# A transformer layer on 8 cores: the first layer norm with tokens on partitions, and TensorE on zeros until the first block is normalised

## The chip, the cores and the metric

One Trainium2 chip, all 8 cores. Each core takes 1024 of the 8192 tokens through the whole layer, with no traffic between cores. The metric is device time in microseconds (us) of the slowest core; lower is better.

## What is computed

The reference, cut to its last lines and to what feeds them:

```python
def _layernorm(x, axis=-1, eps=1e-5):
    m = jnp.mean(x, axis=axis, keepdims=True)
    v = jnp.var(x, axis=axis, keepdims=True)
    return (x - m) / jnp.sqrt(v + eps)
...
x = x + _L0_attn_ref(_layernorm(x), Wq, Wk, Wv, Wo, bo, lq1, lq2, lk1, lk2)
x = x + _L0_ffn_ref(_layernorm(x), w_gate, w_up, w_down)
```

`_L0_attn_ref` makes q, k and v with three 2048 x 2048 products, lets the 16 heads of each single token attend to one another (a difference of two softmaxes weighted by lambda), normalises each head by its root mean square and applies Wo. `_L0_ffn_ref` is silu(gate) times up, two kept of each four, times down, with an inner width of 8192.

## The kernel before, in words

**Tiling.** A core's tokens are two halves of 512, each half four token blocks of 128 (b = 0 to 7). The products of the layer are a list of dense blocks (`BLOCKS`, n counts them): in each, 16 matmuls of 128 x 512 in bf16 add up over the 2048 inputs into one PSUM bank `pd`, three banks in turn. n = 0 to 15 are v of the first half (kind "v": block n is token block n % 4 against 512 columns of Wv, which take four weight tiles of 512 KB), n = 16 to 31 q and n = 32 to 47 k of the first half; q, k and v of the second half start at n = 48, then come Wo and the feed-forward part. The order is written out by hand, engine by engine. A dense block waits until ScalarE or VectorE has emptied the bank of block n - 3 (`emptied`).

**Weights.** They come through 8 slots `ws` on SyncE's queue, in order; a slot is filled again when the last block that reads it is done (`tile_in`, L252 to L256). At the start SyncE's queue holds, in this order: constants, ones, x block 0, tile 0, x block 1, tile 1, x block 2, tile 2, x block 3, tile 3, tiles 4 to 7, x blocks 4 and 5 (L258 to L268). Of x each block is 1024 KB, and has features on partitions, as the dense products need their input.

**The first layer norm** (`ln1_...`) therefore sums over partitions, which TensorE does. For each token block VectorE casts x to bf16 (`ln1_cast`, L547), ScalarE squares it (L440), TensorE multiplies both by ones, 16 matmuls of 128 x 128 for the mean (L333) and 16 for the mean square (L336); VectorE and ScalarE make the variance and the reciprocal root (L556, L446 to L452), VectorE subtracts (L557) and scales (L561) into `act`. For blocks 0 to 3 this is the start of the program: TensorE runs the sums of blocks 0 and 1, then dense block 0, the sums of 2, dense block 1, the sums of 3, and dense blocks 2, 3, ... Dense block n (n < 4) waits for `l1_ap`, n + 1 (L390). For token blocks 4 to 7 the norm is laid between the q blocks at `LN1_AT` (n = 17, 20, 25, 28), with the sums on TensorE behind n = 18, 21, 26 and 29. x blocks 0 to 3 stay in `x1A` and serve later as the residual; blocks 4 and 5 use two buffers `xsb`, which GpSimd's queue fills again for 6 and 7 (L293).

**ScalarE** evicts v blocks (L499, `vtk`) and q and k blocks (L510); **GpSimd** stores v to DRAM (L288).

Of the kernel before, what the change touches and what calls it, by code (L numbers as in the profile page):

```python
# [8 lines left out]
F32 = mybir.dt.float32  # L9
# [24 lines left out]
C_BO, C_PM, C_EPS, C_RMS, C_LQ = 0, 16, 18, 19, 24  # L34
# [69 lines left out]
def build_program():  # L104
# [3 lines left out]
    x_d = nc.dram_tensor("x", [8, 128, NCH * 128], F32, kind="ExternalInput").ap()  # L108
    wq_d = nc.dram_tensor("wq", [NCH, 128, DIM], BF16, kind="ExternalInput").ap()
# [7 lines left out]
    ones_d = nc.dram_tensor("ones", [128, 256], BF16, kind="ExternalInput").ap()  # L117
# [24 lines left out]
    xbb = [place("xbb%d" % k, 2048, BF16, at=at_b + 4096 * k) for k in range(2)]  # L142
    sqb = [place("sqb%d" % k, 2048, BF16, at=at_b + 8192 + 4096 * k) for k in range(2)]
    m2a = [place("m2a%d" % k, 128, F32, at=at_b + 16384 + 512 * k) for k in range(2)]
    vra = [place("vra%d" % k, 128, F32, at=at_b + 18432 + 512 * k) for k in range(2)]
    rsa = [place("rsa%d" % k, 128, BF16, at=at_b + 20480 + 256 * k) for k in range(2)]
# [30 lines left out]
    ones = place("ones_s", 256, BF16)  # L177
# [4 lines left out]
    cm = place("cm", 4, F32)  # L182

# [5 lines left out]
    def sem(name):  # L189
# [4 lines left out]
    xr_in = sem("x_residual_in")  # L194
# [41 lines left out]
    def ln1_banks(b):  # L236
        if b % 2 == 0:
            return lg[:, 0:128], lg[:, 512:640]
        return po[0][:, 0:128], pm[:, 0:128]
# [4 lines left out]
    eps_col = cst[:, C_EPS:C_EPS + 1]  # L244
    rms_col = cst[:, C_RMS:C_RMS + 1]

    with nc.Block("main") as blk:
# [3 lines left out]
        def _(e):  # L251
# [27 lines left out]
        def _(e):  # L279
            for k in range(2):  # L280
                e.memset(bd[k][:, :], 0.0).then_inc(a_bd, 1)
            stored = 0
            for n, (kind, hf, i) in enumerate(BLOCKS):
# [6 lines left out]
                for b in (6, 7):  # L290
                    if n == LN1_AT[b] - 4:
                        e.wait_ge(l1_ap, b - 1)
                        e.dma_start(xs_of(b), x_d[b]).then_inc(x_in[b], 16)  # L293
                for u in range(16):
                    if n == BASE[u] - 2:
# [10 lines left out]
                        if u >= 2:  # L306
# [16 lines left out]
        def _(e):  # L323
            def ln1_sums(b):
                mean, ex2 = ln1_banks(b)
                if b == 0:
                    e.wait_ge(c_in, 32)
                e.wait_ge(l1_cast, b + 1)
                e.wait_ge(l1_sq, b + 1)
                if b >= 2:  # L330
                    e.wait_ge(l1_ap, b - 1)
                for c in range(NCH):
                    e.matmul(mean, ones[:, 0:128], xbb[b % 2][:, 128 * c:128 * (c + 1)],  # L333
                             start=(c == 0), stop=(c == NCH - 1))
# [495 lines left out]
```

## Time and profile before

| | us |
|---|---|
| median of 3 runs | 1846.75 (1846.57 to 1846.91) |
| the profiled execution's own time | 1846.9 |
| its span, slowest core (core 0) | 1845.3 |
| spans of the eight cores | 1843.5 to 1845.3 |
| TensorE busy in the slowest core | 1810.3 |
| VectorE busy | 711.7 |
| ScalarE busy | 363.0 |

The span runs from the first to the last instruction of the slowest core; the run's own time is 1.6 us longer. The timeline has a row for each run of like instructions on an engine: when the first starts, how long the row lasts, engine, line of the kernel, tiles written and read, and in brackets how long the engine was idle before and what ended that. TensorE's records sometimes lack one or two matmuls of a row. Matmuls are pipelined, so a row's duration holds the tail of the last one, and starts of rows are closer than the durations.

### The profile page before, as it was taken

How to read it: one execution, taken by the hardware profiler on the slowest of the kernel's cores; microseconds unless marked ns; L12 is line 12 of the kernel's file. 1: busy time of each engine (PE TensorE's matmuls, PEld its weight loads, DVE VectorE, ACT ScalarE, POOL GpSimd, SP SyncE). 2: the span in 40 equal slices, each digit the busy share in tenths (PEclk: the TensorE clock that was granted, in tenths of full speed). 3: DMA queues.
4: the chain of work that ended last, by engine and by line, in shares of the span. 5: the costliest groups of instructions: out<-in, count | busy, mean ns of one | idle time of the engine just before them, and what ended most of it. 6: DMA issues, size and time to landing. Idle time of an engine off the chain costs nothing.

```text
span 1845.3 us, 25272 instructions; the slowest of 8 cores (1843.5 to 1845.3 us)
## 1 busy us (share of the span) xinstructions
PE 1810.3 (98%) x9461; PEld 844.3 (46%) x9640; DVE 711.7 (39%) x1068; ACT 363.0 (20%) x447; POOL 75.3 (4%) x124
## 2 busy tenths in 40 slices
PE   5999999999999999999999999999999999999999
PEld 3454444444444444444444444444444444444444
DVE  4030155354545453454243335443343143323411
ACT  3135566312322321221200001000000000000000
POOL 0100111002000000000000000100000000000000
PEclk9999999999999999999999999999999999999999
DMA  7564666456545445444744454644444444444445
GB/s 248 191 216 145 195 180 178 147 171 188 176 163 163 164 154 166 161 152 148 232 158 148 150 192 160 194 156 153 149 157 151 149 157 151 149 156 152 150 156 150
DMA packets 91221, 308.05 MB, mean 167 GB/s; under 512 B 10464, under 2 KB 18912, under 8 KB 89568
## 3 DMA queue, kind: packets, MB, share of 16 engines
q1 hardware_dynamic: 83328, 279.16, 46.8%
q0 software_dynamic: 7776, 27.27, 4.8%
q8 instruction: 80, 1.31, 0.3%
q14 instruction: 37, 0.30, 0.1%
HBM read 285.42 MB, written 12.58 MB: 161 GB/s over the span
## 4 chain that ended last, share of the span: by engine, by line
PE 96%; DVE 1%; DMA 1%; issue 1%; ACT 0%; SPq 0%; DVEq 0%; ACTq 0%
PE pd L411 88%; PE pd L401 6%; DMA ws<-wv 1%; PE lg L360 1%; PE po L371 0%; PE pm L379 0%; PE lg L333 0%; PE lg L336 0%; PE po L333 0%; PE pm L336 0%; ACT L474 0%; DVE xbb L557 0%; SPq L256 0%; SPq L264 0%; DVE mhl L668 0%
## 5 line engine op out<-in xcount | busy, mean ns | idle before, releaser
L411 PE MATMUL pd<-act,ws 128*128 128x512 bf16 x5507 | 1215.3, 379 | 8.1 <-issue 2.1
L411 PEld LDWEIGHTS pd<-act,ws 128*128 128x128 bf16 x5632 | 549.0, 98 | 656.6
L411 PE MATMUL pd<-hid,ws 128*128 128x512 bf16 x2006 | 442.7, 379 | 3.4 <-DVE x1A L737 0.7
L411 PEld LDWEIGHTS pd<-hid,ws 128*128 128x128 bf16 x2048 | 199.7, 98 | 242.6 <-issue 3.8
L727 DVE TENSOR_TENSOR hid<-gs,pd 128x512 bf16<-128x512 f32 x128 | 90.7, 708 | 481.1 <-PE pd L411 458.6
L524 ACT ACTIVATE gs<-pd 128x512 f32<-128x512 f32 x128 | 76.5, 598 | 768.9 <-PE pd L411 749.7
L401 PE MATMUL pd<-ws,act 128*128 128x512 bf16 x501 | 112.7, 381 | 6.3 <-DMA ws<-wv 4.5
L737 DVE TENSOR_TENSOR x1B<-x1B,pd 128x512 f32<-128x512 f32 x64 | 43.6, 687 | 152.2 <-PE pd L411 143.8
L737 DVE TENSOR_TENSOR x1A<-x1A,pd 128x512 f32<-128x512 f32 x64 | 44.2, 700 | 108.0 <-PE pd L411 105.1
L401 PEld LDWEIGHTS pd<-ws,act 128*128 128x128 bf16 x512 | 49.8, 98 | 65.4 <-issue 7.0
L645 DVE TENSOR_TENSOR act<-po,rso 128x512 bf16<-128x512 f32 x32 | 34.1, 1065 | 86.8 <-ACT rso L478 86.6
L610 DVE TENSOR_REDUCE amx<-lg 128x32 f32<-128x1024 f32 x16 | 19.8, 1240 | 71.2 <-PE lg L360 71.2
L524 ACT ACT_TABLE_LOAD x20 | 25.7, 1283 | 79.5 <-PE pd L411 76.6
L510 ACT ACTIVATE kB<-pd 128x512 bf16<-128x512 f32 x16 | 37.4, 2339 | 19.4 <-PE pd L411 19.4
L510 ACT ACTIVATE kA<-pd 128x512 bf16<-128x512 f32 x16 | 37.4, 2335 | 19.6 <-PE pd L411 19.6
L517 ACT ACTIVATE sq<-x1B 128x512 f32<-128x512 f32 x16 | 10.1, 632 | 125.7 <-DVE x1B L713 125.7
L499 ACT ACTIVATE vtk<-pd 128x512 bf16<-128x512 f32 x32 | 19.1, 596 | 74.9 <-PE pd L401 74.9
L556 DVE TENSOR_TENSOR vra<-lg,m2a 128x128 f32<-128x128 f32 x4 | 1.2, 292 | 78.1 <-ACT m2a L446 78.1
L470 ACT ACTIVATE sqo<-po 128x512 bf16<-128x512 f32 x32 | 20.2, 633 | 53.0 <-PE po L371 53.0
L464 ACT ACTIVATE ex<-lg 128x1024 bf16<-128x1024 f32 x16 | 16.4, 1025 | 69.9 <-DVE lg L614 69.8
L639 DVE STREAM_TRANSPOSE bd<-dm 32x256 bf16<-32x256 bf16 x64 | 27.9, 436 | 5.7 <-DVE dm L632 3.4
L474 ACT ACTIVATE pm<-pm,cst_s 128x512 f32<-128x512 f32 x32 | 25.3, 789 | 11.9 <-PE pm L379 11.8
(101 smaller groups left out, 767.7 us busy)
## 6 DMA issues: line engine op xcount, KB each, us to landing
ws<-wg SPq DMA_DIRECT2D x128, 512.0 KB, 3.4
ws<-wu SPq DMA_DIRECT2D x128, 512.0 KB, 3.4
ws<-wd SPq DMA_DIRECT2D x128, 512.0 KB, 3.4
ws<-wv SPq DMA_DIRECT2D x32, 512.0 KB, 4.2
ws<-wq SPq DMA_DIRECT2D x32, 512.0 KB, 4.5
ws<-wk SPq DMA_DIRECT2D x32, 512.0 KB, 3.4
ws<-wo SPq DMA_DIRECT2D x32, 512.0 KB, 3.8
x1A<-x SPq DMA_DIRECT2D x4, 1024.0 KB, 13.4
```

What stands on the lines that cost most here:

```text
L401: ins = e.matmul(bank[:, :], act[hf][:, tok:tok + 128], w_slot(w)[:, 512 * (c % 4):512 * (c % 4 + 1)], start=(c == 0), stop=(c == NCH - 1))
L411: ins = e.matmul(bank[:, :], w_slot(w)[:, 128 * c:128 * (c + 1)], rhs, start=(c == 0), stop=(c == NCH - 1))
L470: e.activation(sqo[:, :], po[k][:, :], AF.Square).then_inc(a_sq, 1)
L474: e.activation(pm[:, :], pm[:, :], AF.Ln, bias=eps_col).then_inc(a_log, 1)
L499: e.activation(vtk[evicted_v % 4][:, :], pd[n % 3][:, :], AF.Copy).then_inc(v_ev, 1)
L510: e.activation(dst, src, AF.Copy).then_inc(qk_ev, 1)
L524: e.activation(gs[gi % 2][:, :], pd[n % 3][:, :], AF.Silu).then_inc(silu, 1)
L610: e.tensor_reduce(amx[:, :], l3, AX.X, ALU.max).then_inc(a_mx, 1)
L639: e.transpose(bd[u % 2][rows, :].rearrange("p (g c) -> p g c", g=8)[:, :, 32 * tp:32 * tp + 32], dm[rows, :].rearrange("p (g c) -> p g c", ...
L645: e.tensor_tensor(act[u // 8][:, :].rearrange("p (h t) -> p h t", h=H)[:, :, t0:t0 + 32], po[k][:, :].rearrange("p (t h) -> p h t", h=H), ...
L727: e.tensor_tensor(hid_chunk(q, s), gs[gi % 2][:, :], bank[:, :], ALU.mult).then_inc(hid, 1)
L737: e.tensor_tensor(x1_chunk(hf, co), x1_chunk(hf, co), bank[:, :].rearrange("p (b t) -> p b t", b=4), ALU.add).then_inc(yad, 1)
```

## The change

A second copy of x, `xt`, comes with tokens on partitions. For each token block VectorE takes mean and variance along the row (`ln1_stats`: 4 bn_stats of 512 columns and a bn_aggr), ScalarE makes the reciprocal root of one column (`ln1_rstd`), and VectorE normalises in one instruction to bf16 (`ln1_norm`, tile `xn`). The result must then be transposed. Token blocks 0 to 3: TensorE transposes (`ln1_turn`, 16 of 128 x 128, two PSUM tiles of 8) and ScalarE evicts both (`ln1_evict`). Token blocks 4 to 7: a transposing DMA from ScalarE's queue (`ln1_turn_dma`) at n = 19, 22, 27 and 30. The sums over ones are gone everywhere.

The first four dense blocks are cut into pieces of 4 matmuls by weight tile (`first_values`) and interleaved with the transposes; dense block 3 uses `po[0]`, so that four banks are open. Ahead of all, TensorE multiplies zeros (28 matmuls of 128 x 512 of `bd[0]`, into `pm`, read by nobody). SyncE's queue: x block 0 in two halves comes first, then ones (now 96 KB, with an identity), x 1, tile 0, x 2, tile 1, x 3, tiles 2 and 3, the constants (140 KB), tiles 4 to 7 and x 4 and 5. Because `x1A` now holds x the other way round, GpSimd's queue reloads the residual of the first half (4 DMAs of 1024 KB) at n = 16. Epsilon is a memset.

```diff
+    def bank_of(n):
+        return po[0] if n == 3 else pd[n % 3]
+
+    def turned(b, k):
+
         if b % 2 == 0:
-            return lg[:, 0:128], lg[:, 512:640]
-        return po[0][:, 0:128], pm[:, 0:128]
+            return lg[:, 512 * k:512 * (k + 1)].bitcast(BF16)
+        return (po[1] if k == 0 else pm)[:, :].bitcast(BF16)
...
+            for k in range(2):
+                cols = slice(1024 * k, 1024 * (k + 1))
+                e.dma_start(xs_of(0)[:, cols], xt_d[0][:, cols]).then_inc((x_first, x_in[0])[k], 16)
+            e.dma_start(ones[:, :], ones_d).then_inc(o_in, 16)
+            e.dma_start(xs_of(1), xt_d[1]).then_inc(x_in[1], 16)
             for w in range(4):
                 tile_in(w)
-                if w < 3:
-                    e.dma_start(xs_of(w + 1), x_d[w + 1]).then_inc(x_in[w + 1], 16)
+                if w < 2:
+                    e.dma_start(xs_of(w + 2), xt_d[w + 2]).then_inc(x_in[w + 2], 16)
+            e.dma_start(cst[:, :], cst_d).then_inc(c_in, 16)
...
+            e.memset(epst[:, :], EPS).then_inc(c_set, 1)
...
+                if n == AT["q", 0, 0]:
+                    e.wait_ge(l1_nrm, 4)
+                    for b in range(4):
+                        e.dma_start(x1[0][:, 2048 * b:2048 * (b + 1)], x_d[b]).then_inc(xr_in[0], 16)
...
+            def ln1_turn(b):
+
+                e.wait_ge(l1_nrm, b + 1)
+                for k in range(2):
+                    if b >= 2:
+                        e.wait_ge(l1_ev, 2 * (b - 2) + k + 1)
+                    for c in range(8):
+                        at = 128 * (8 * k + c)
+                        ins = e.transpose(turned(b, k)[:, 128 * c:128 * (c + 1)], xn[b % 2][:, at:at + 128],
+                                          ones[:, 256:384])
+                    ins.then_inc(l1_pt, 1)
+
+            def first_values(n, pieces):
+
+                for k in pieces:
+                    e.wait_ge(l1_ev, 2 * n + 1 + k // 2)
+                    e.wait_ge(w_in[k], 16)
+                    for c in range(4 * k, 4 * k + 4):
+                        tok = HALF * c + 128 * n
+                        ins = e.matmul(bank_of(n)[:, :], act[0][:, tok:tok + 128], ws[k][:, 512 * (c % 4):512 * (c % 4 + 1)],
+                                       start=(c == 0), stop=(c == NCH - 1))
+                    if k == 3:
+                        ins.then_inc(blk_mm, 1)
...
-            ln1_sums(0)
-            ln1_sums(1)
-            for n in range(NB):
+            e.wait_ge(a_bd, 1)
+            for _ in range(28):
+                e.matmul(pm[:, :], bd[0][:, 0:128], bd[0][:, 0:512], start=True, stop=True)
+            e.wait_ge(o_in, 16)
+            ln1_turn(0)
+            first_values(0, (0,))
+            ln1_turn(1)
+            first_values(0, (1,))
+            first_values(1, (0, 1))
+            ln1_turn(2)
+            for n in range(2):
+                first_values(n, (2,))
+            first_values(2, (0, 1, 2))
+            first_values(0, (3,))
+            ln1_turn(3)
+            for n in (1, 2):
+                first_values(n, (3,))
+            first_values(3, range(4))
+            for n in range(4, NB):
                 dense(n)
-                if n < 2:
-                    ln1_sums(n + 2)
-                for b in (4, 5, 6, 7):
-                    if n == LN1_AT[b] + 1:
-                        ln1_sums(b)
...
+            def ln1_rstd(b):
+                e.wait_ge(l1_mv, b + 1)
                 if b >= 2:
-                    e.wait_ge(l1_mm, b - 1)
-                e.activation(sqb[b % 2][:, :], xs_of(b), AF.Square).then_inc(l1_sq, 1)
-
-            def ln1_rstd(b):
-                e.wait_ge(l1_mm, b + 1)
-                if b >= 2:
-                    e.wait_ge(l1_var, b - 1)
-                e.activation(m2a[b % 2][:, :], ln1_banks(b)[0], AF.Square).then_inc(l1_m2, 1)
-                e.wait_ge(l1_var, b + 1)
-                e.activation(vra[b % 2][:, :], vra[b % 2][:, :], AF.Ln, bias=eps_col).then_inc(l1_log, 1)
+                    e.wait_ge(l1_nrm, b - 1)
+                e.activation(lrs[b % 2][:, :], lmv[b % 2][:, 1:2], AF.Ln, bias=eps_col).then_inc(l1_log, 1)
                 e.wait_ge(l1_log, b + 1)
-                if b >= 2:
-                    e.wait_ge(l1_ap, b - 1)
-                e.activation(rsa[b % 2][:, :], vra[b % 2][:, :], AF.Exp, scale=-0.5).then_inc(l1_rs, 1)
+                e.activation(lrs[b % 2][:, :], lrs[b % 2][:, :], AF.Exp, scale=-0.5).then_inc(l1_rs, 1)
+
+            def ln1_evict(b):
+                for k in range(2):
+                    e.wait_ge(l1_pt, 2 * b + k + 1)
+                    e.activation(act_block(b)[:, 8 * k:8 * (k + 1)],
+                                 turned(b, k).rearrange("p (c t) -> p c t", c=8), AF.Copy).then_inc(l1_ev, 1)
+
+            def ln1_turn_dma(b):
+                e.wait_ge(l1_nrm, b + 1)
+                e.dma_start_transpose(act_block(b), xn[b % 2][:, :]).then_inc(l1_in[b], 16)
...
+            e.activation(first[:, :], epst[:, :], AF.Ln)
+            for b in range(4):
+                ln1_rstd(b)
+                ln1_evict(b)
...
-                    if n == LN1_AT[b]:
-                        ln1_square(b)
+                    if n == LN1_AT[b] + 1:
+                        ln1_rstd(b)
                     if n == LN1_AT[b] + 2:
-                        ln1_rstd(b)
...
+            def ln1_stats(b):
+                if b == 0:
+                    e.wait_ge(x_first, 16)
+                else:
+                    e.wait_ge(x_in[b], 16)
                 if b >= 2:
                     e.wait_ge(l1_rs, b - 1)
-                e.tensor_tensor(vra[b % 2][:, :], ex2, m2a[b % 2][:, :], ALU.subtract).then_inc(l1_var, 1)
-                e.tensor_tensor(tc, xs, mean.unsqueeze(1).to_broadcast([128, NCH, 128]), ALU.subtract
-                                ).then_inc(l1_cen, 1)
-                e.wait_ge(l1_cen, b + 1)
+                for k in range(4):
+                    if b == 0 and k == 2:
+                        e.wait_ge(x_in[0], 16)
+                    e.bn_stats(lst[b % 2][:, 6 * k:6 * k + 6], xs_of(b)[:, 512 * k:512 * (k + 1)]).then_inc(l1_st, 1)
+                e.wait_ge(l1_st, 4 * (b + 1))
+                e.bn_aggr(lmv[b % 2][:, :], lst[b % 2][:, :]).then_inc(l1_mv, 1)
+
+            def ln1_norm(b):
+                e.wait_ge(l1_mv, b + 1)
                 e.wait_ge(l1_rs, b + 1)
-                e.tensor_tensor(act_block(b), tc, rsa[b % 2][:, :].unsqueeze(1).to_broadcast([128, NCH, 128]),
-                                ALU.mult).then_inc(l1_ap, 1)
+                if b in (2, 3, 4, 5):
+                    e.wait_ge(l1_pt, 2 * (b - 1) if b < 4 else 8)
+                if b >= 6:
+                    e.wait_ge(l1_in[b - 2], 16)
+                e.tensor_scalar(xn[b % 2][:, :], xs_of(b), lmv[b % 2][:, 0:1], lrs[b % 2][:, :],
+                                ALU.subtract, ALU.mult).then_inc(l1_nrm, 1)
...
-                        ln1_cast(b)
-                    if n == LN1_AT[b] + 2:
-                        ln1_apply(b)
+                        ln1_stats(b)
+                    if n == LN1_AT[b] + 1:
+                        ln1_norm(b)
```

How the order of instructions moves, at the places of which the prediction speaks. TensorE at the start of the program before (`ws0` to `ws3` are the first four weight tiles, `pd0` to `pd2` the banks; every row of `act0` reads normalised input):

```order
L333 MATMUL lg<-xbb0_53,ones_s_109 128x128 x16
L336 MATMUL lg<-sqb0_55,ones_s_109 128x128 x16
L333 MATMUL po0<-xbb1_54,ones_s_109 128x128 x16
L336 MATMUL pm<-sqb1_56,ones_s_109 128x128 x16
L401 MATMUL pd0<-ws0_65,act0_43 128x512 x4
L401 MATMUL pd0<-ws1_66,act0_43 128x512 x4
L401 MATMUL pd0<-ws2_67,act0_43 128x512 x4
L401 MATMUL pd0<-ws3_68,act0_43 128x512 x4
L333 MATMUL lg<-xbb0_53,ones_s_109 128x128 x16
L336 MATMUL lg<-sqb0_55,ones_s_109 128x128 x16
L401 MATMUL pd1<-ws0_65,act0_43 128x512 x4
L401 MATMUL pd1<-ws1_66,act0_43 128x512 x4
```

TensorE with the change, from the transposes of token block 2, whose rows go to `lg`, or to `po1` and `pm`, on:

```order
L359 MATMUL pd0<-ws2_65,act0_43 128x512 x4
L359 MATMUL pd1<-ws2_65,act0_43 128x512 x4
L359 MATMUL pd2<-ws0_63,act0_43 128x512 x4
L359 MATMUL pd2<-ws1_64,act0_43 128x512 x4
L359 MATMUL pd2<-ws2_65,act0_43 128x512 x4
L359 MATMUL pd0<-ws3_66,act0_43 128x512 x4
L348 MATMUL po1<-ones_s_107,xn1_54 128x128 x8
L348 MATMUL pm<-ones_s_107,xn1_54 128x128 x8
L359 MATMUL pd1<-ws3_66,act0_43 128x512 x4
L359 MATMUL pd2<-ws3_66,act0_43 128x512 x4
L359 MATMUL po0<-ws0_63,act0_43 128x512 x4
L359 MATMUL po0<-ws1_64,act0_43 128x512 x4
```

Where a dense block ran its four weight tiles through before the next sums, the pieces that need tile `ws2` or `ws3` now stand behind all those that need `ws0` and `ws1` only, and of the norm TensorE has 16 transposes a block instead of 32 products.

ScalarE around q blocks 16 to 21 before (`sqb`, `m2a`, `vra` and `rsa` are the norm of token block 4, then 5):

```order
L510 ACTIVATE qA<-pd 128x2x256 [waits block_matmuls] x2
L440 ACTIVATE sqb_55<-xsb_79 128x2048 [waits x_in4,ln1_sums]
L510 ACTIVATE qA<-pd 128x2x256 [waits block_matmuls] x2
L446 ACTIVATE m2a_57<-lg 128x128 [waits ln1_sums,ln1_var]
L448 ACTIVATE vra_59<-vra_59,cst_s 128x128 [waits ln1_var]
L452 ACTIVATE rsa_61<-vra_59 128x128 [waits ln1_log,ln1_applied]
L510 ACTIVATE qA<-pd 128x2x256 [waits block_matmuls]
L440 ACTIVATE sqb_56<-xsb_80 128x2048 [waits x_in5,ln1_sums]
L510 ACTIVATE qA<-pd 128x2x256 [waits block_matmuls] x2
```

and with the change:

```order
L538 ACTIVATE qA<-pd 128x2x256 [waits block_matmuls] x3
L474 ACTIVATE lrs_59<-lmv_57,epst 128x1 [waits ln1_mean_var,ln1_normed]
L476 ACTIVATE lrs_59<-lrs_59 128x1 [waits ln1_log]
L538 ACTIVATE qA<-pd 128x2x256 [waits block_matmuls]
L486 DMA_TRANSPOSE act_44<-xn_53 128x16x128 [waits ln1_normed]
L538 ACTIVATE qA<-pd 128x2x256 [waits block_matmuls] x2
L474 ACTIVATE lrs_60<-lmv_58,epst 128x1 [waits ln1_mean_var,ln1_normed]
L476 ACTIVATE lrs_60<-lrs_60 128x1 [waits ln1_log]
L538 ACTIVATE qA<-pd 128x2x256 [waits block_matmuls]
L486 DMA_TRANSPOSE act_44<-xn_54 128x16x128 [waits ln1_normed]
```

The squares and the mean's square are gone from ScalarE; in their place it issues the transposing DMA, in its own order between two q evictions, and behind a wait for VectorE's normalised block.

## Rows read from the trace of the kernel before

**Rows 1.** The page: span, busy time of engines, chain that ended last
```profile
span 1845.3 us, 25272 instructions; the slowest of 8 cores (1843.5 to 1845.3 us)
...
PE 1810.3 (98%) x9461; PEld 844.3 (46%) x9640; DVE 711.7 (39%) x1068; ACT 363.0 (20%) x447; POOL 75.3 (4%) x124
...
PE 96%; DVE 1%; DMA 1%; issue 1%; ACT 0%; SPq 0%; DVEq 0%; ACTq 0%
```

**Rows 2.** Timeline of core 0, 0 to 75 us
```profile
1.05 1.84 POOL L281 MEMSET bd<- 128x1024 bf16 x2 [0.35 <-POOLq L105]
...
9.37 1.23 DVE L547 CAST xbb<-x1A 128x2048 bf16<-128x2048 f32 x1 [9.37 <-DMA x1A<-x]
...
12.69 1.86 PE L333 MATMUL lg<-xbb,ones_s 128*128 128x128 bf16 x16 [12.69 <-ACT sqb L440]
...
14.72 1.23 DVE L547 CAST xbb<-x1A 128x2048 bf16<-128x2048 f32 x1 [4.13 <-DMA x1A<-x]
...
16.77 1.05 PE L333 MATMUL po<-xbb,ones_s 128*128 128x128 bf16 x16 [0.69 <-ACT sqb L440]
...
17.10 2.28 DVE L557 TENSOR_TENSOR xbb<-x1A,lg 128x2048 bf16<-128x2048 f32 x1
...
19.43 1.91 ACT L440 ACTIVATE sqb<-x1A 128x2048 bf16<-128x2048 f32 x1 [1.34 <-DMA x1A<-x]
...
21.25 2.54 PE L401 MATMUL pd<-ws,act 128*128 128x512 bf16 x11 [2.53 <-DMA ws<-wv]
...
24.55 1.91 ACT L440 ACTIVATE sqb<-x1A 128x2048 bf16<-128x2048 f32 x1 [1.25 <-DMA x1A<-x]
...
25.79 1.70 PE L401 MATMUL pd<-ws,act 128*128 128x512 bf16 x4 [2.00 <-DMA ws<-wv]
...
39.89 0.15 DVE L700 TENSOR_TENSOR lnl<-lex 128x1 f32<-128x1 f32 x1
...
40.23 35.12 PE L401 MATMUL pd<-ws,act 128*128 128x512 bf16 x159 [1.28 <-DVE act L561]
...
43.93 16.90 SPq L256 DMA_DIRECT2D ws<-wv  x8
```

**Rows 3.** Timeline of TensorE, core 3, 0 to 52 us
```profile
core 3 of [0, 1, 2, 3, 4, 5, 6, 7], span 1844.5 us
...
21.52 5.28 PE L401 MATMUL pd<-ws,act 128*128 128x512 bf16 x16 [2.12 <-DVE act L561]
...
38.56 13.76 PE L401 MATMUL pd<-ws,act 128*128 128x512 bf16 x63 [1.28 <-DVE act L561]
```

**Rows 4.** Core 0 in stretches: engines busy, granted clock, DMA share, GB/s
```profile
10.00:15.00 5.00, 2.31 (x23) 2.34 (x24) 0.87 (x2) 2.82 (x3) 0.00 (x0) 1.00 0.97 324
...
25.00:30.00 5.00, 4.21 (x35) 3.30 (x36) 2.13 (x2) 1.46 (x1) 0.00 (x0) 0.66 1.04 359
```

**Rows 5.** The page: two groups, busy us, mean ns of one
```profile
L610 DVE TENSOR_REDUCE amx<-lg 128x32 f32<-128x1024 f32 x16 | 19.8, 1240 | 71.2 <-PE lg L360 71.2
...
L464 ACT ACTIVATE ex<-lg 128x1024 bf16<-128x1024 f32 x16 | 16.4, 1025 | 69.9 <-DVE lg L614 69.8
```

**Rows 6.** Timeline of core 0, from 82 to 115 us
```profile
85.12 10.52 PE L411 MATMUL pd<-act,ws 128*128 128x512 bf16 x47
...
88.83 0.60 ACT L510 ACTIVATE qA<-pd 128x512 bf16<-128x512 f32 x1 [2.80 <-PE pd L411]
...
95.48 1.06 PE L333 MATMUL lg<-xbb,ones_s 128*128 128x128 bf16 x16
...
96.37 1.06 PE L336 MATMUL lg<-sqb,ones_s 128*128 128x128 bf16 x16
...
97.48 10.31 PE L411 MATMUL pd<-act,ws 128*128 128x512 bf16 x47
```

**Rows 7.** DMA issues, whole span: count, KB each, median us to landing
```profile
v<-vd POOLq DMA_DIRECT2D x16, 256.0 KB, 5.1
x1B<-x POOLq DMA_DIRECT2D x4, 1024.0 KB, 13.9
```

More of the change, by code:

```diff
@@ L108, in build_program @@
     x_d = nc.dram_tensor("x", [8, 128, NCH * 128], F32, kind="ExternalInput").ap()
+    xt_d = nc.dram_tensor("xt", [8, 128, DIM], F32, kind="ExternalInput").ap()
     wq_d = nc.dram_tensor("wq", [NCH, 128, DIM], BF16, kind="ExternalInput").ap()
@@ L116, in build_program @@
     cst_d = nc.dram_tensor("cst", [128, C_ALL], F32, kind="ExternalInput").ap()
-    ones_d = nc.dram_tensor("ones", [128, 256], BF16, kind="ExternalInput").ap()
+    ones_d = nc.dram_tensor("ones", [128, 384], BF16, kind="ExternalInput").ap()
     y_d = nc.dram_tensor("y", [2, NCH, 128, HALF], F32, kind="ExternalOutput").ap()
@@ L141, in build_program @@
     x1 = [place("x1A", NCH * HALF, F32), place("x1B", NCH * HALF, F32, at=at_b)]
[L142 to L146, printed above, removed]
+    xn = [place("xn%d" % k, 2048, BF16, at=at_b + 4096 * k) for k in range(2)]
+    lst = [place("lst%d" % k, 24, F32, at=at_b + 8192 + 128 * k) for k in range(2)]
+    lmv = [place("lmv%d" % k, 2, F32, at=at_b + 8448 + 32 * k) for k in range(2)]
+    lrs = [place("lrs%d" % k, 1, F32, at=at_b + 8512 + 32 * k) for k in range(2)]
     kd = [place("kd%d" % k, 2048, BF16) for k in range(2)]
@@ L176, in build_program @@
     cst = place("cst_s", C_ALL, F32)
-    ones = place("ones_s", 256, BF16)
+    ones = place("ones_s", 384, BF16)
     lpr = place("lpr", 128, F32)
@@ L182, in build_program @@
     cm = place("cm", 4, F32)
+    epst = place("epst", 1, F32)
+    first = place("first", 1, F32)
     pd = [stk.enter_context(nc.psum_tensor("pd%d" % k, [128, 512], F32)) for k in range(3)]
@@ L323, in _ @@
         def _(e):
[L324 to L329, printed above, removed]
-                if b >= 2:
[L331 to L334, printed above, removed]
-                for c in range(NCH):
-                    ins = e.matmul(ex2, ones[:, 0:128], sqb[b % 2][:, 128 * c:128 * (c + 1)],
-                                   start=(c == 0), stop=(c == NCH - 1))
-                ins.then_inc(l1_mm, 1)
+            def ln1_turn(b):
[18 more added lines that the diff above has]
+                        ins.then_inc(blk_mm, 1)
             def ln2_sums(hf):
@@ L388, in dense @@
                     e.wait_ge(a_ap, 16 * (hf + 1))
-                if kind in "vq" and (kind == "v" and i < 4 and hf == 0):
-                    e.wait_ge(l1_ap, i + 1)
-                if kind == "q" and i == 0:
-                    e.wait_ge(l1_ap, 4 * (hf + 1))
+                if kind == "q" and i == 0 and hf == 1:
+                    for b in range(4, 8):
+                        e.wait_ge(l1_in[b], 16)
                 if kind == "d" and i % 16 == 0:
@@ L683, in keep_two @@
                                        ALU.is_le, ALU.mult).then_inc(msk, 1)
-            e.wait_ge(c_in, 32)
-            ln1_cast(0)
-            ln1_cast(1)
+            for b in range(4):
+                ln1_stats(b)
+                ln1_norm(b)
+            e.wait_ge(c_in, 16)
             e.tensor_tensor(lpr[:, :], cst[:, C_LQ:C_LQ + 128], cst[:, C_LQ + 128:C_LQ + 256], ALU.mult
```

84 lines of the change are left out of this document (29 added, 55 removed).

## The prediction

> **What bounds the kernel now.** I read the page first: in the slowest core TensorE is busy for 1810.3 of 1845.3 us, and 96% of the chain that ended last is TensorE [rows 1]. So time comes only from TensorE's own work or from the 35 us in which it idles, and I looked for both where the change is. The timeline from 0 to 75 us [rows 2] shows the idle time: nothing until 12.69 us, then the sums, then waits for x, weights and VectorE, until block 3 starts at 40.23. From there TensorE runs without a gap: block 16 starts at 85.12 [rows 6], 13 blocks later, so a dense block takes 3.453 us and a matmul of 512 columns 0.216. Block 4 hence starts at 43.7 in core 0, and the row of SyncE's queue at 43.93, a tile that waits for block 3, agrees. In core 3 block 3 starts at 38.56 [rows 3], so block 4 at 42.0. What lies behind is the same: 1845.3 - 43.7 = 1801.6 in core 0, and 1844.5 - 42.0 = 1802.5 in core 3 [rows 3]. I count the start of block 4 and what lies behind it apart.
>
> **Term 1, the sums between the q blocks.** Sixteen sums start at 95.48 and the next sixteen at 96.37 [rows 6]: 0.89 us for 16, 1.79 for the 32 of a token block, in a stretch in which TensorE is the bound. Token blocks 4 to 7 lose them all, and a DMA transposes instead: 4 x 1.79 = **-7.2 us**. What was idle there before is nothing; so the whole is gained if nothing new is waited for (below).
>
> **Term 2, the start of block 4.** First when data land. Before, x blocks 1, 2 and 3 land at 14.72, 19.43 and 24.55, where VectorE's or ScalarE's waits for them end, and tile 3 at 25.79 [rows 2]. From one x to the next the queue has 1536 KB, in 4.7 and 5.1 us: 3.2 us for 1024 KB, and the DMA engines are 97% busy [rows 4]. Counting KB in the queue's order, x 1, 2, 3 and tile 3 ended at 2764, 4300, 5836 and 6348 before. With the change (x 0, ones, x 1, tile 0, x 2, tile 1, x 3, tile 2, tile 3) the ends are x 0 1024, x 1 2144, tile 0 2656, x 2 3680, tile 1 4192, x 3 5216, tile 2 5728, tile 3 6240. By the same line: x 0 8.7 us, x 1 12.8, tile 0 14.4, x 2 17.5, tile 1 19.1, x 3 22.6, **tile 2 24.2**, tile 3 25.4.
>
> Then VectorE, one token block after the other. Four bn_stats of 512 columns are not in this trace. Below stands a quarter of the cast of 2048 columns, 0.31 us each (1.23 in all [rows 2]); above, 0.62 from the reduction of 1024 columns in 1.24 [rows 5]. They are reductions of float32, so I take 0.62, 2.5 us for four. bn_aggr, Ln and Exp of a column or two and four hand-overs: a tiny VectorE instruction takes 0.15 (L700 [rows 2]), so some 0.9. The normalising instruction reads 2048 float32 and writes bf16, as the cast does (1.23); the subtraction with a second operand takes 2.28 [rows 2]. I take 1.23. Sum 4.6 us a token block, at most 5.7. So the norms end at 12.2, 17.4, 22.3 and 27.3 (each from the later of the block before and its x). Sixteen transposes are priced as sixteen sums of 128 columns, 0.9 us, and an eviction of 1024 columns as that of 1024 logits, 1.03 [rows 5].
>
> TensorE, from the order printed above: when tile 2 lands at 24.2, the transposes of token blocks 0 to 2 and the pieces of dense blocks 0 and 1 on tiles 0 and 1 are done; what is left is 8 matmuls, 12, 4, the last transposes, 8 and 16, together 48 x 0.216 + 0.9 = 11.3 us. The norm of block 3, done at 27.3, is wanted at 29.4, its first eviction, done by 31.0, at 32.1. So block 4 starts at **35.5**: the bound is tile 2, then TensorE. A VectorE at its dear end (norm of block 3 at about 31.6, eviction, then 3.5 us for dense block 3) gives 37.0; at its cheap end nothing, since tile 2 binds. Had tile 2 been there early, the last x would give 27.3 + 2 + 3.5 = 32.8, the low end.
>
> The zeros: their operand is set after one of the two memsets (1.84 us for both, from 1.05 on [rows 2]), so they start near 2.1. The first matmuls of the trace run at half pace, 16 in 1.86 us at 12.69 against 1.05 at 16.77 [rows 2]: 1.2 GHz, then 2.4 (the granted-clock column shows 1.00 for that stretch [rows 4]; I go by the pace). If the zeros are slow for as long, 4.1 us, they take 10 x 0.43 + 18 x 0.216 = 8.2 us and end at 10.3, before the first norm at 12.2; if they were slow throughout, 12.1 us, they end at 14.2, and only transposes that have time are late. I price them at nothing either way. What they can give is pace later: of the first dense blocks, core 0 has a stretch at 0.66 of the clock [rows 4], 16 matmuls of core 3 take 5.28 us where 3.62 is normal [rows 3].
>
> I add 0.6 us for the slowest of eight cores (before, they lay 0.7 us apart with core 0 another 1.3 behind). Term 2 for the slowest core: 36.1 - 43.7 = **-7.6 us**.
>
> **Edits that I price at nothing.** ScalarE loses four squares and more in the q stage. Its new transposing DMAs stand between q evictions, which take 0.60 us [rows 6] of each 3.45; with three banks TensorE waits for the eviction behind it only if an issue holds ScalarE for some 9 us. The wait for VectorE's norm in front of it is met, since VectorE is idle there. The reload of the residual goes on GpSimd's queue behind the v stores, 4096 KB more at about 78 us; SyncE's tiles need 512 KB each 3.45 us, 152 GB/s of about 330 [rows 4], and are fetched seven blocks ahead. The rest takes some 22 us (the same amount landed in 13.9 us in the median later on [rows 7]). Behind it on that queue stand x blocks 6 and 7: x 6 is asked for near 90 and lands near 107, while ScalarE waits for it only behind q block 26, at 116, and TensorE feels that from 121 on. If this cover of 14 us went, each further microsecond would cost one. The residual itself is needed at the first Wo block, over 100 us later. Wait for ones, epsilon and constants: they come early or are not yet wanted; the constants' 140 KB move behind tile 3, lambda being wanted only by the attention.
>
> **Sum.** 1846.9 - 7.2 - 7.6 = 1832.1 for the profiled execution; it stands 0.15 above the median of the runs, so **1832.0 us**, 0.8% faster.
>
> **Rivals.** (a) *The clock falls in the gaps.* Between 10 and 24 us TensorE still does only some 6 us of work (16 matmuls, 48 transposes) and waits for x and tiles, as it did before, and before it lost the clock just then [rows 3, 4]. One such loss in the last 11.3 us costs 16 matmuls x 0.216 = 3.5 us (by core 3's row 1.7), giving 1833.7 to 1835.5. For it: the same gaps; against it: the zeros make TensorE busy from 2 us on, and the gaps are shorter. The Trainium skill (TensorE: Matmul & The Clock Gate, HAM oscillation) says that a kernel which stops for its DMAs between bursts starts each burst slow again; by that rule this case holds, and the half-pace row of core 3 agrees with it. Together with VectorE's dear end it reaches 1837. Chance 0.2.
>
> (b) *The transposing DMA is slow*, the case on the other side. No such transfer is in the trace. Nearest is v from DRAM in pieces of 256 bytes, 256 KB in 5.1 us [rows 7]; 512 KB like it take 10. If it moved pieces of 32 bytes, eight times as many, 82 us each. All four must be done when q of the second half starts: block 48, at 35.5 + 44 x 3.453 = 187.4, and the first is issued near 91.5. So up to 24 us each (96 in all) they cost nothing; at 27.7 they have eaten the gain; at 82 TensorE stands for 4 x 58 = 232 us, 2064 in all. Low end: 256 KB from a queue that is free, 5.1 or less, nothing either. For it: no row shows the kind, and each output piece lies elsewhere. Against it: the nearest row is five times below the point that decides. The Trainium skill (Advanced Engine Details and Errata, X-Bar Transpose) says that transposing DMAs on trn2 are as fast as plain ones; by it one takes what a tile of 512 KB does, and nothing is lost. No run here shows it yet. Chance 0.06.
>
> (c) *The start does not come forward*: weights or x land later than my line says, since cores share the memory, and only term 1 is left with a few microseconds: 1835 to 1840. Against it: the same bytes, less 108 KB, in nearly the same order. Chance 0.05.
>
> **How the numbers follow.** Forecast 0.69, (a) 0.2, (b) 0.06, (c) 0.05. The range: low end 32.8 instead of 35.5 and the slowest-core addition left out, 1828.7; high end the top of (a), 1837. Beyond lie (b), most of (c) and what my prices miss. A measurement of this kernel tells 0.2% (3.7 us) from no change. Faster by more: forecast, (a) and (c), 0.94, less 0.02 for costs that I don't see: 0.92. Within 0.2%: 0.03, these and the part of (b) near 27 us. Slower: 0.05, the rest of (b).
>
> **What would show it.** In the changed profile: zeros from near 2 us to near 10; VectorE's norm rows 4.6 us apart in cost; block 4 at 35 to 37 in all cores; no TensorE row of the norm after that, and 3.45 us a block through the q stage without a wait; the transposing DMAs landing in under 24 us. The forecast is wrong if TensorE's waits name ScalarE or a DMA between 75 and 190 us, if block 4 starts behind 39, or if a 128 x 512 row at half pace stands behind 24 us.

## The result

The changed kernel takes 1850.0 us (median of 17 runs), the kernel before 1847.25 beside it: ratio 1.0017, 95% interval 1.001 to 1.0024, so **0.17% slower**. The forecast was 1832.0 (range 1828.7 to 1837.0). Disturbed runs, in which one die ran far behind, are left out of every ratio and range here, and do not move these medians by more than 0.3 us. The profiled execution took 1850.02 us; the page is that of core 6.

```profile
span 1848.5 us, 25129 instructions; the slowest of 8 cores (1844.1 to 1848.5 us)
...
PE 1822.0 (99%) x9476; PEld 836.2 (45%) x9476; DVE 704.9 (38%) x1084; ACT 351.7 (19%) x440; POOL 77.1 (4%) x129
...
q10 hardware_dynamic: 8320, 2.10, 0.5%
...
PE 95%; ACTq 1%; DVE 1%; DMA 1%; ACT 0%; issue 0%; SPq 0%; POOL 0%; DVEq 0%; POOLq 0%
```

ACTq, ScalarE's issuing of DMAs, is in the chain now, and q10 is its queue: 8320 packets for 2.10 MB, 252 bytes each. The rest is told in core 0, which the rows of before show too (its span went from 1845.3 to 1847.9). Here are TensorE's rows of the first 60 us, against [rows 2]:

```profile
2.19 8.82 PE L440 MATMUL pm<-bd 128*128 128x512 bf16 x28 [2.19 <-POOL bd L293]
13.16 1.05 PE L348 MATMUL lg<-ones_s,xn 128*128 128x128 bf16 x16 [2.15 <-DVE xn L592]
15.52 1.87 PE L359 MATMUL pd<-ws,act 128*128 128x512 bf16 x4 [1.30 <-DMA ws<-wv]
...
20.86 4.60 PE L359 MATMUL pd<-ws,act 128*128 128x512 bf16 x12
25.30 1.06 PE L348 MATMUL lg<-ones_s,xn 128*128 128x128 bf16 x16
...
33.99 3.62 PE L359 MATMUL po<-ws,act 128*128 128x512 bf16 x16
37.44 22.82 PE L424 MATMUL pd<-ws,act 128*128 128x512 bf16 x105
```

The start did come forward: block 4 begins at 37.44, where it began at 43.7, and at 35.1 to 37.6 over the cores. And this is the q stage, where [rows 6] stood, with TensorE's, ScalarE's and GpSimd's rows of the timeline:

```profile
85.79 27.79 PE L434 MATMUL pd<-act,ws 128*128 128x512 bf16 x128
...
92.65 0.53 POOL L305 DMA_DIRECT2D xsb<-xt  x1 [9.66 <-DVE xn L592]
92.96 0.60 ACT L538 ACTIVATE qA<-pd 128x512 bf16<-128x512 f32 x1 [2.38 <-PE pd L434]
93.03 1.70 ACTq L486 DMA_TRANSPOSE act<-xn  x1
...
103.01 0.53 POOL L305 DMA_DIRECT2D xsb<-xt  x1 [9.83 <-DVE xn L592]
103.32 0.60 ACT L538 ACTIVATE qA<-pd 128x512 bf16<-128x512 f32 x1 [2.38 <-PE pd L434]
103.39 23.41 ACTq L486 DMA_TRANSPOSE act<-xn  x1
...
126.90 1.57 ACT L538 ACTIVATE qA<-pd 128x512 bf16<-128x512 f32 x3 [22.99 <-issue]
...
127.75 12.46 PE L434 MATMUL pd<-act,ws 128*128 128x512 bf16 x51 [14.17 <-ACT qA L538]
...
136.28 3.69 ACTq L486 DMA_TRANSPOSE act<-xn  x1
```

The sums are gone. But ScalarE spends **23.41 us in issuing** the second transposing DMA (ACTq). The q evictions behind it wait, the three banks are full, and TensorE stands for 14.17 us. What the first of the two was doing meanwhile stands in the DMA issues of 92 to 100 us (count, KB each, median us from issue to landing):

```profile
ws<-wq SPq DMA_DIRECT2D x3, 512.0 KB, 22.8
xsb<-xt POOLq DMA_DIRECT2D x1, 1024.0 KB, 21.6
act<-xn ACTq DMA_TRANSPOSE x1, 34.0
```

It lands 34.0 us after its issue, at 127.0; the second issue ends at 126.8. The DMA engines are full from 85 to 125 us with the residual's 4096 KB (issued near 81), x blocks 6 and 7 and SyncE's tiles (the last three columns are granted clock, DMA share, GB/s):

```profile
85.00:95.00 10.00, 10.00 (x48) 4.54 (x47) 3.99 (x6) 2.18 (x5) 0.53 (x1) 1.00 0.99 304
...
105.00:115.00 10.00, 8.58 (x40) 3.72 (x38) 0.55 (x1) 0.00 (x0) 0.00 (x0) 1.00 0.98 325
115.00:125.00 10.00, 0.00 (x0) 0.00 (x0) 2.18 (x5) 0.00 (x0) 0.00 (x0) 0.59 1.03 380
125.00:135.00 10.00, 7.25 (x28) 3.11 (x29) 0.99 (x1) 2.56 (x6) 0.00 (x0) 0.73 0.53 125
```

All eight cores show it: first landing 31.9 to 34.0 us, second issue 21.3 to 23.4, TensorE's wait 12.0 to 14.2.

**Account of core 0**: start -6.2, sums -7.2, wait +14.2. After the wait TensorE runs its first six matmuls at the lower pace, 0.43 us apart (granted clock 0.50 from 127 to 130 us), 6 x 0.21 = +1.3; and the attention's first logits wait 0.3 for kd. Together +2.4 us; the spans differ by 2.6.

### The profile page after: what moved, and what is told of

Read it like the earlier page. It is cut to its first block, busy times and chain, and to the rows that moved or that the text cites. A ratio compares the mean times of both kernels' runs of the same rounds, so it can differ in the third digit from the quotient of the medians.

```text
span 1848.5 us, 25129 instructions; the slowest of 8 cores (1844.1 to 1848.5 us)
## 1 busy us (share of the span) xinstructions
PE 1822.0 (99%) x9476; PEld 836.2 (45%) x9476; DVE 704.9 (38%) x1084; ACT 351.7 (19%) x440; POOL 77.1 (4%) x129
## 3 DMA queue, kind: packets, MB, share of 16 engines
q10 hardware_dynamic: 8320, 2.10, 0.5%
## 4 chain that ended last, share of the span: by engine, by line
PE 95%; ACTq 1%; DVE 1%; DMA 1%; ACT 0%; issue 0%; SPq 0%; POOL 0%; DVEq 0%; POOLq 0%
PE pd L434 87%; PE pd L424 5%; ACTq L486 1%; PE lg L384 1%; DMA x1A<-xt 1%; PE pd L359 1%; DMA kd<-kA 0%; PE po L395 0%; PE pm L403 0%; PE po L359 0%; ACT L508 0%; DVE lst L581 0%; ACT kA L538 0%; PE po L348 0%; DVE mcmp L701 0%
## 5 line engine op out<-in xcount | busy, mean ns | idle before, releaser
L434 PE MATMUL pd<-act,ws 128*128 128x512 bf16 x5632 | 1228.2, 379 | 13.4 <-ACT qA L538 13.4
L424 PE MATMUL pd<-ws,act 128*128 128x512 bf16 x448 | 98.3, 379 | 0.0
L424 PEld LDWEIGHTS pd<-ws,act 128*128 128x128 bf16 x448 | 43.7, 98 | 52.2
L538 ACT ACTIVATE kB<-pd 128x512 bf16<-128x512 f32 x16 | 37.4, 2339 | 19.7 <-PE pd L434 19.7
L592 DVE TENSOR_SCALAR xn<-xsb,lmv,lrs 128x2048 bf16<-128x2048 f32 x4 | 5.4, 1347 | 81.7 <-ACT lrs L476 81.7
L508 ACT ACTIVATE pm<-pm,epst 128x512 f32<-128x512 f32 x32 | 25.2, 789 | 12.2 <-PE pm L403 12.1
```

The source lines that it names most:

```text
L424: ins = e.matmul(bank[:, :], act[hf][:, tok:tok + 128], w_slot(w)[:, 512 * (c % 4):512 * (c % 4 + 1)], start=(c == 0), stop=(c == NCH - 1))
L434: ins = e.matmul(bank[:, :], w_slot(w)[:, 128 * c:128 * (c + 1)], rhs, start=(c == 0), stop=(c == NCH - 1))
L508: e.activation(pm[:, :], pm[:, :], AF.Ln, bias=eps_col).then_inc(a_log, 1)
L538: e.activation(dst, src, AF.Copy).then_inc(qk_ev, 1)
```

## The experiments

Theory: the transposing DMAs move small pieces, starve beside the bulk loads, and ScalarE's queue holds its engine until the first has nearly landed. Rivals: such a DMA is slow by itself, or the issue is long whatever the queue holds. Each edit is to the changed kernel unless another is named.

**e4_pe_turns**, no DMA at all: TensorE transposes token blocks 4 to 7 too.

```
 # TensorE, in the q stage
+                for b in (4, 5, 6, 7):
+                    if n == LN1_AT[b] + 2:
+                        ln1_turn(b)
 # ScalarE
-                        ln1_turn_dma(b)
+                        ln1_evict(b)
...
```

The waits of `ln1_norm` and of q block 48 follow the transposes on TensorE.

> The changed kernel, with token blocks 4 to 7 transposed by TensorE and evicted by ScalarE as blocks 0 to 3 are, in place of the transposing DMAs; the reload stays at block 16. All theories on the DMA: no wait of TensorE for a q eviction. TensorE pays 16 transposes a token block, 4 x 0.9 = 3.6 us, of the 7.2 that the sums took. Time 1836 to 1839. If a wait of over 3 us stays in the q stage, the stall did not come from the transposing DMA at all.

1836.9 us, ratio 0.9945 (0.9934 to 0.9956). There is no wait in the q stage; 16 transposes take from 89.96 to 90.85:

```profile
89.96 1.06 PE L348 MATMUL lg<-ones_s,xn 128*128 128x128 bf16 x16
...
90.85 10.52 PE L433 MATMUL pd<-act,ws 128*128 128x512 bf16 x48
```

So the loss hangs on the DMAs. The rest of the change gains 10 us. In core 0, where block 4 starts at 34.70: -9.0 for the start and -3.6 for four times 0.89 of transposes in place of 1.79 of sums make -12.6, and its span went from 1845.3 to 1832.8.

**e3_plain_copy**: the same 512 KB in the same pieces of 256 bytes by a plain DMA; it leaves the transposition out.

```
-                e.dma_start_transpose(act_block(b), xn[b % 2][:, :])
+                e.dma_start(act_block(b), xn[b % 2][:, :].rearrange("p (c t) -> p c t", c=NCH))
```

> The changed kernel, with each transposing DMA replaced by a plain DMA of the same 512 KB from xn into the same places of act (sixteen pieces of 256 bytes a partition), on the same queue at the same points; the second half's input is then not transposed, which this run leaves out. The reload stays at block 16. If small pieces next to bulk traffic are what is starved, whatever their kind: the second issue again blocks ScalarE for over 10 us, time 1845 to 1850. If only the transposing kind fills the queue: issues under 3 us, no wait of TensorE for a q eviction, time 1833 to 1836. I hold the second for likelier, 0.6.

1843.4 us (one run). The likelier expectation missed: the plain DMA blocks ScalarE as well, for 17 us, and TensorE waits 6.6 to 8.0 us. Core 0:

```profile
92.38 0.68 ACTq L486 DMA_DIRECT2D act<-xn  x1
...
102.74 16.92 ACTq L486 DMA_DIRECT2D act<-xn  x1
...
120.61 29.65 PE L434 MATMUL pd<-act,ws 128*128 128x512 bf16 x124 [7.68 <-ACT qA L538]
...
130.57 0.60 ACTq L486 DMA_DIRECT2D act<-xn  x1
```

The first two land 34.6 and 26.5 us after their issue (33.2 to 34.9 and 24.8 to 26.9 over the cores); the later two, with nothing bulky beside them, in 5.9 to 6.8, issued in 0.60. So such a DMA is starved beside bulk whether it transposes or not; that it does adds some 6 us to the blocked issue. And the blocked issue ends here at 119.7, 7 us before the first DMA lands at 127.0: its end does not hang on that landing alone.

**e1_late_reload**: the residual's reload placed at block 34 of GpSimd's program.

```
-                if n == AT["q", 0, 0]:
+                if n == AT["k", 0, 2]:
```

> The changed kernel, with the reload of the residual (4096 KB on GpSimd's queue) issued at block 34 instead of block 16, so that it stands behind all four transposing DMAs. Theory A (the first transposing DMA is starved by the reload, and ScalarE's queue takes the second only when the first is nearly through): the issue at block 22, 22.6 us in the changed kernel, falls to under 6 us, TensorE's wait of 13.4 us for the eviction of a q block and the half-pace matmuls behind it (1.9 us) go, time 1833 to 1836. Rival B (the transposing DMA is slow or dear to issue by itself, whatever else moves): the second issue is again 20 us or more, time 1848 to 1850. Rival C (the loads of x blocks 6 and 7 and the weight tiles suffice to starve it): a wait of 3 to 10 us stays, 1838 to 1845.

Ratio 1.0091 (1.0039 to 1.0143), worse. The edit did not do what I meant: GpSimd's program has no wait between x block 7 and this place, so the reload went out at 102, right behind the second transposing DMA. Core 3, the worst (span 1870.9):

```profile
101.98 46.03 ACTq L486 DMA_TRANSPOSE act<-xn  x1
102.15 2.08 POOL L326 DMA_DIRECT2D x1A<-x  x4
148.96 21.31 PE L434 MATMUL pd<-act,ws 128*128 128x512 bf16 x86 [36.79 <-ACT qA L538]
```

The other seven cores say more. Without the reload beside it the first transposing DMA lands after 11.7 to 17.0 us, 1.3 to 6.6 us into the second issue. The second issue lasts 20.0 to 24.9 us all the same, so it goes on for 17 to 20 us with the first DMA landed. Core 5 (its two issues, then the landing of the first):

```profile
91.50 1.46 ACTq L486 DMA_TRANSPOSE act<-xn  x1
101.86 21.21 ACTq L486 DMA_TRANSPOSE act<-xn  x1
...
act<-xn ACTq DMA_TRANSPOSE x1, 11.7
```

So the theory needs a correction: the issue is not held until the one before has landed, but for as long as its queue moves slowly, with its own pieces. It ends 3.9 to 5.5 us before its own DMA lands (2.0 in the changed kernel).

**e2_half_reload**: half of it at block 16, half at block 34, which likewise went out at 102.

```
-                if n == AT["q", 0, 0]:
+                if n in (AT["q", 0, 0], AT["k", 0, 2]):
...
-                    for b in range(4):
+                    for b in ((0, 1) if n == AT["q", 0, 0] else (2, 3)):
```

> The changed kernel, with half of the reload (2048 KB) left at block 16 and half moved to block 34. A dose between the changed kernel and the one with all of it moved. Theory A: the first transposing DMA lands 6 to 8 us earlier than in the changed kernel (33.3 us from issue to landing there), the second issue takes 12 to 16 us, TensorE's wait falls from 13.4 to 4 to 8 us, time 1839 to 1844. Rival B: nothing changes, 1850.

1863.96 us (one run), second issues of 22.3 to 38.2 us, waits of 13 to 29 us. In both runs bulk put beside the second DMA alone, or beside each, holds the second issue as long as in the changed kernel or longer; how the length goes with the amount they don't show, as the cores of one run differ by a factor of two.

**e6_early_reload**: the reload ahead of them, at block 8.

```
-                if n == AT["q", 0, 0]:
+                if n == 8:
```

> The changed kernel, with the reload at block 8 (about 51 us) instead of block 16, so that it has landed before the first transposing DMA is issued at about 92 us; SyncE's queue then has time to catch up too. Theory A: as with the reload behind, 1833 to 1837. Rival B: 1848 to 1850. If this one is fast and the one with the reload behind too, it is the reload's overlap that counts and nothing else about its place.

Ratio 1.0004 (0.9984 to 1.0024), runs from 1839.4 to 1857.6, not the 1833 to 1837 expected. In the profiled one four cores wait for a q eviction, 0.7 to 8.9 us; a core without that wait spans 1831.5, two others 1837.1 and 1837.4. The place has a price of its own: the stores of v stand behind the reload on GpSimd's queue, ScalarE waits for them, and TensorE waits 0.9 to 5.8 us for an eviction of v in every core. So this run does not price the reload's overlap by itself.

**e5_reload_behind**: the reload waits for all four transposed blocks.

```
-                if n == AT["q", 0, 0]:
-                    e.wait_ge(l1_nrm, 4)
+                if n == AT["k", 0, 2]:
+                    for b in range(4, 8):
+                        e.wait_ge(l1_in[b], 16)
```

> The changed kernel, with the reload of the residual behind an explicit wait for all four transposing DMAs. The earlier try to put it at block 34 failed as an edit: GpSimd's program runs ahead of TensorE, and the reload went out at 102 us, in the middle of the second transposing DMA. Now only weight tiles and x blocks 6 and 7 move beside the transposing DMAs. Theory A (bulk traffic starves them): second issue under 6 us, no wait of TensorE for a q eviction, 1833 to 1837. Rival B (slow by themselves): second issue about 20 us, 1848 to 1850. Rival C (x block 6 and the tiles that SyncE has fallen behind with are enough): 1837 to 1845. After the first result I give A 0.5, C 0.3, B 0.2.

Ratio 1.0017 (0.9997 to 1.0036), runs from 1841.7 to 1856.4: no gain that stands clear of its spread. The likelier expectation missed again, but the cores part now. Five have no wait and span 1830.2 to 1831.6; cores 3, 7 and 5 wait 7.4, 13.4 and 14.2 us. Their first transposing DMA lands after 23.0, 28.2 and 32.8 us, the others' after 11.5 to 14.6. In other runs other cores are the long ones. What is left beside the DMAs is SyncE's tiles and x blocks 6 and 7: x 6 goes out 0.3 us ahead of the first transposing DMA, x 7 ahead of the second.

**e9_loads_too**, on e5: x blocks 6 and 7 wait until the transposed block before them has landed.

```
                     if n == LN1_AT[b] - 4:
                         e.wait_ge(l1_nrm, b - 1)
+                        e.wait_ge(l1_in[b - 2], 16)
```

> As the kernel with the reload behind the transposing DMAs, and the loads of x blocks 6 and 7 behind them as well: x 6 waits until the first has landed, x 7 until the second. In the run before, five of eight cores had no wait of TensorE and spans of 1830 to 1832 us, and three waited 7 to 14 us; in those the first transposing DMA was still on its way when x 7 and the second were issued. Theory C (any bulk load beside a transposing DMA can hold it up, x 6 and x 7 too): the first lands in 6 to 10 us in all eight cores, the second issue takes under 8 us, no wait of TensorE for a q eviction anywhere, spans 1829 to 1834, 1833 to 1836 us. Rival D (the weight tiles alone do it): in two or three cores the first still takes 20 us or more, 1840 to 1850.

Ratio **0.9932** (0.9918 to 0.9946), 1833.3 to 1833.9 us and once 1838.2, the profiled run, where core 2 waits 3.5 us. The first transposing DMA lands in 5.6 to 7.1 us in all cores, the second is issued in 4.7 to 6.6. Core 0:

```profile
90.96 1.41 ACTq L488 DMA_TRANSPOSE act<-xn  x1
...
97.12 0.54 POOL L306 DMA_DIRECT2D xsb<-xt  x1 [18.32 <-DMA act<-xn]
...
101.32 5.14 ACTq L488 DMA_TRANSPOSE act<-xn  x1
106.56 0.60 ACT L540 ACTIVATE qA<-pd 128x512 bf16<-128x512 f32 x1 [4.71 <-issue]
```

So such a DMA is not slow by itself. The two loads are moved, though, not taken away: x 6 goes out when the first has landed and is still on its way 1 to 5 us into the second issue. And in core 2 x 7 (116.7 to 125.6) runs beside the third (issued at 118.6), which lands after 19.0 us; the third and fourth issues there take 7.8 and 10.8 us, and the wait of 3.5 us stands behind them.

**e10_loads_only**: only those two loads gated, the reload back at block 16.

```
+                        e.wait_ge(l1_in[b - 2], 16)
```

> The changed kernel with the reload of the residual where it was (block 16), and only the loads of x blocks 6 and 7 behind the transposing DMAs: the fourth corner of the square of reload and loads. If the reload by itself holds the first one up: 20 us or more from issue to landing in all cores, second issue over 8 us in all of them, 1843 to 1850. If the loads were the whole cause: as with both behind, 1833 to 1836. I hold the first for likelier, 0.75.

1848.8 us (one run): first landing 28.6 to 33.5 us, second issue 17.6 to 20.9, waits 8.4 to 13.1. This closes a square: with reload and loads beside the first two DMAs 1850.0, with the loads alone 1841.7 to 1856.4, with the reload alone 1848.8, with both behind a landing 1833.9. Either of the two is enough to bring the stall, the reload in every core, the loads in some.

The last three are on the zeros and the clock. **e7_no_zeros**, on e4:

```
-            e.wait_ge(a_bd, 1)
-            for _ in range(28):
-                e.matmul(pm[:, :], bd[0][:, 0:128], bd[0][:, 0:512], start=True, stop=True)
```

> The kernel with token blocks 4 to 7 transposed by TensorE (1836.9 us), without the 28 products of zeros. There the clock falls between 14 and 25 us in most cores in spite of the zeros. If the zeros give nothing by that time: the same within 0.5 us. If they do: TensorE is at half pace for the first transposes and on through the twelve matmuls ahead of the third token block's, and block 4 starts 1 to 3 us later in the slowest core, 1838 to 1840. I give the first 0.6.

Ratio 0.9943 (0.993 to 0.9956), 1836.2 to 1837.6 against e4's 1836.3 to 1837.4: the zeros give nothing. **e8_more_zeros**, on e4: 41 more of them fill the gaps between the pieces of the first blocks.

```
+            def zeros(count):
+                for _ in range(count):
+                    e.matmul(pd[2][:, :], bd[0][:, 0:128], bd[0][:, 0:512], start=True, stop=True)
```

> The kernel with token blocks 4 to 7 transposed by TensorE, with 41 further products of zeros laid into the gaps of the first stage (8 more before the transposes of token block 0, and 6, 14, 5 and 8 between the pieces up to the third token block's transposes), into a bank that nobody reads. If the clock falls because of the gaps: no 128 x 512 row at half pace behind 14 us, block 4 starts at 34.5 to 35.5 in all cores, 1835 to 1836, 1 to 2 us faster than without them. If the zeros delay the pieces instead: block 4 later than 37, 1837 or more.

Ratio 0.9949 (0.9935 to 0.9963), 1837.5 to 1838.2. The higher pace was held (12 matmuls in 2.75, where the changed kernel has 4.60), yet block 4 starts no earlier:

```profile
20.07 2.75 PE L359 MATMUL pd<-ws,act 128*128 128x512 bf16 x12
...
33.08 3.62 PE L359 MATMUL po<-ws,act 128*128 128x512 bf16 x16
36.54 8.80 PE L423 MATMUL pd<-ws,act 128*128 128x512 bf16 x40
```

In e7 the same core starts it at 36.59, and over the cores e8 is the later one (36.3 to 38.3 against 35.0 to 36.7). The place that decides is the third token block. Its transposes can start 0.25 us after VectorE's norm of it. In e7 they do in six cores, and in the other two 0.75 and 1.06 us after, where the 12 matmuls ahead ran at the lower pace. In e8 it is 1.2 to 1.6 us in every core: the norm ends at 22.75 in core 0, the 8 zeros of the last gap at 24.4. So e8 pays in zeros what it saves in pace, and it does not price the pace alone. The bound comes from the spread instead: the latest start without the 41 added zeros is 1.21 us after the norm (core 6 of the changed kernel), so the lower pace costs the start some 1.0 us at most, and in most cores 0.2 or less. **e11_loads_no_zeros** is e9 without the 28 zeros (the edit of e7):

> As the kernel with reload and loads behind the transposing DMAs, without the 28 products of zeros. They gave nothing where TensorE transposed (1836.8 without, 1836.9 with): the same here within 1 us, 1833 to 1836.

Ratio **0.9927** (0.9913 to 0.9942), 1832.6 to 1834.0 us, in the profiled run no core over 1831.0 in span. It is faster than both kernels, and the same as e9 within the spread of the runs.

## Why the prediction was wrong

- **The step that failed** is in "Edits that I price at nothing". It asked what the reload and x blocks 6 and 7 do to their own readers, and found cover. It never asked what they do to the transposing DMAs beside them. (x 6 itself landed at 114.3, 7 us later than forecast, and still inside its cover.) The point from which it would hurt was named there, an issue that holds ScalarE for some 9 us, and it held: 23.4 - 14.2 = 9.2 in core 0, and likewise in the other cores. Only the price of the issue was taken as small, with no row behind it. A wait of TensorE for ScalarE between 75 and 190 us, which it named as a sign of being wrong, is what came.
- **Rival (b)** had the right object with the wrong deadline. It priced the landing against block 48, 24 us for each of four. What decided was the length of the second issue, 10 us after the first: whatever goes beyond 9.2 us of it is TensorE's wait at once (13.7 and 4.5 us in core 3 of e6, 46.0 and 36.8 in core 3 of e1). In the changed kernel it lasted until the first DMA had all but landed; by e1 it can also last 17 to 20 us longer than that. Its nearest row, 256 KB in 5.1 us [rows 7], was a fair one for a quiet machine: e9's first take 5.6 to 7.1 for 512 KB. On the page cited there, Advanced Engine Details and Errata of the Trainium skill (X-Bar Transpose, transposing as fast as plain): among quiet runs e9 and e3 (5.6 to 7.1, 5.9 to 6.8) agree with it in landing. In issue the two kinds differ: 3.5 to 4.6 us for the third and fourth of the changed kernel against 0.60 for the plain ones, and some 6 us more beside bulk loads.
- **Term 1** was right: four times 1.79 us of sums are gone and q blocks stand 3.45 us apart outside the stall. e4, which pays half of them as transposes (3.6 us), is 1836.9 - 1833.9 = 3.0 slower than e9.
- **Term 2** was about right, with a spread that I had not given it: in core 0 block 4 starts at 37.4 here, at 36.5, 35.4 and 34.7 in e11, e9 and e4, where 35.5 was forecast and 36.1 for the slowest core; so -6.2 to -9.0 us for the -7.6 (from 43.7). Its reason was partly wrong. bn_stats of 512 columns takes 0.62 us as taken, but a token block costs VectorE 5.0 to 5.2 us instead of 4.6, mostly in hand-overs. So the norm of the third token block binds, where I had tile 2: block 4 starts 12.1 us behind that block's transposes, which start as soon as it is done in most cores, and 1.06 us after it in core 0 (0.8 of it the lower pace). The zeros, priced at nothing, were worth nothing (e7), and end near 11 instead of 10.3 in core 0.
- **Rival (a)** happened in its premise (4 matmuls in 1.87 us, 12 in 4.60) and hardly in its price: some 1.0 us at most at the start, where 1.7 to 3.5 was forecast. The rule cited there (the Trainium skill, TensorE: Matmul & The Clock Gate, HAM oscillation) agrees with those rows, and with the stretch after the stall, where the lower pace did cost 1.3 us.
- **Rival (c)** is out: the start came forward.
- The two terms together stand: in core 0 of e11, -7.2 for the start and -7.2 for the sums make -14.4, and its span went from 1845.3 to 1831.0, -14.3. With the reload and the two loads behind a landing the kernel takes 1833.9, inside the range given; that is another program than the one forecast.

What is only argued: that it is the small size of the pieces that starves such a DMA, with the engines sharing their time by packet. For it stands x block 6, 1024 KB in large pieces (GpSimd's queue moved 1.77 MB in 248 packets from 92 to 100 us) issued 0.4 us earlier in core 0, which landed in 21.6 us, while the 512 KB took 34.0. But no run gave ScalarE's queue a DMA of large pieces, none put the bulk on another queue than GpSimd's, and the tiles of 512 KB were slowed as much (3.8 to 22.8 us, part of it behind one another in their queue). What inside the queue holds the issue was not separated either. And it stays open why in e5 three cores of eight run away and five do not, with the same program.

## What to carry to other kernels

Price the issue of a DMA by what moves beside it and by what its queue still holds, not by its instruction: a DMA that nobody needs for 80 us can block the issuing engine, with its evictions, while it is issued. Ask of every bulk load that comes near a DMA of small pieces what it does to that one, and let it wait for that one's landing, not for a place in a program: a block number in a queue without waits is no time. Before filling gaps to hold TensorE's clock, look whether the stretch is bound by its pace at all.

## What the runs showed of the hardware that was not expected

- Issuing a DMA_TRANSPOSE of 128 x 2048 bf16 took ScalarE 1.4 to 2.8 us for the first one of each run, 3.5 to 4.6 for the third and fourth of the changed kernel, with the one before long landed and only weight tiles beside them, and 17.6 to 46.0 for the second one beside the reload (the changed kernel, e1, e2 and e10). In seven cores of e1 17 to 20 us of that came after the one before had landed.
- 512 KB in 256-byte pieces by a plain DMA (e3) landed in 5.9 to 6.8 us quiet and in 33.2 to 34.9 beside bulk, over five times, while in the changed kernel the tiles of 512 KB beside them went from 3.8 to 22.8.
- A full DMA share says little of what is moved. In e5's core 5 it is 1.38 at 154 GB/s, with TensorE's clock falling to 0.51 in the stall that follows:

```profile
105.00:115.00 10.00, 7.82 (x37) 3.33 (x34) 0.26 (x1) 0.00 (x0) 0.00 (x0) 1.00 1.38 154
115.00:125.00 10.00, 0.00 (x0) 0.00 (x0) 0.00 (x0) 0.00 (x0) 0.00 (x0) 0.51 0.86 148
```
